# Transposing four quarters of the normalised tokens instead of seven Strassen-like factors, in the second half's set-up

## The diff under test

TensorE transposes the four quarters of a token pair in the steps `f` = 3 to 6. ScalarE copies each transposed quarter from PSUM back over the quarter in `xs`. GpSimd then makes the same four sums from the transposed quarters. In the steps `f` = 4 to 9 ScalarE and VectorE make the high and low parts of the seven factors from SBUF, in the order 0, 5, 3, 2, 1, 4, 6, two of them in step 8. Semaphores `xq_done`, `xq_raw`, `xq_hi` and `xq_lo` take the place of the counts of `xp_done`, `xp_hi` and `xp_lo` from 28 on.

```diff
+B11, B12, B22, B21 = range(4)
+QUARTER_IN = {3: B11, 4: B12, 5: B22, 6: B21}
+SPLIT_IN = {4: ((0, B11, 0),), 5: ((5, B22, 0),), 6: ((3, B21, 0),), 7: ((2, None, 1),), 8: ((1, None, 2), (4, None, 3)),
+            9: ((6, None, 4),)}
...
+        def token_quarter(t, q):
+            h, d = ((0, 0), (1, 0), (1, 1), (0, 1))[q]
+            return xs[t % 2][:, h, d * HALF:(d + 1) * HALF]
+        def token_source(t, j, q):
+            return token_quarter(t, B12 if j == 4 else q) if j in (0, 3, 4, 5) else ts[:, {2: 0, 1: 1, 6: 2}[j], :]
...
             def pair_sums(s, t):
-                pool.wait_ge(xs_ready, 8 * s + 2 * t + 2)
...
                 if t > 0:
-                    pool.wait_ge(xp_done, 28 * s + 7 * t)
+                    pool.wait_ge(xq_lo, 7 * t)
...
+                pool.wait_ge(xq_raw, 4 * t + B12 + 1)
                 nc.gpsimd.tensor_tensor(ts[:, 0, :], b12, b11, ALU.subtract).then_inc(ts_ready, 1)
+                pool.wait_ge(xq_raw, 4 * t + B22 + 1)
                 pool.wait_ge(ts_ready, made + 1)
                 nc.gpsimd.tensor_tensor(ts[:, 1, :], b22, ts[:, 0, :], ALU.subtract).then_inc(ts_ready, 1)
                 nc.gpsimd.tensor_tensor(b12, b22, b12, ALU.subtract).then_inc(ts_ready, 1)
+                pool.wait_ge(xq_raw, 4 * t + B21 + 1)
                 pool.wait_ge(ts_ready, made + 2)
                 nc.gpsimd.tensor_tensor(ts[:, 2, :], b21, ts[:, 1, :], ALU.subtract).then_inc(ts_ready, 1)
...
-            def pair_tokens_hi(s, t, j):
-                n = 28 * s + PROD * t + j
-                act.wait_ge(xp_done, n + 1)
+            def quarter_raw(t, q):
+                n = 4 * t + q
+                act.wait_ge(xq_done, n + 1)
+                copy(token_quarter(t, q), ps[:, 6 + n % 2, :]).then_inc(xq_raw, 1)
+            def split_hi(s, t, j, q, made):
+                if q is not None:
+                    act.wait_ge(xq_raw, 4 * t + q + 1)
+                else:
+                    act.wait_ge(ts_ready, 16 * s + 4 * t + made)
                 copy(xop_h[j][:, :, t * P:(t + 1) * P],
-                     ps[:, 6 + n % 2, :].rearrange("p (k m) -> p k m", k=KH)).then_inc(xp_hi, 1)
+                     token_source(t, j, q).rearrange("p (k m) -> p k m", k=KH)).then_inc(xq_hi, 1)
...
-            def pair_tokens_lo(s, t, j):
...
+            def split_lo(t, n, j, q):
+                dve.wait_ge(xq_hi, PROD * t + n + 1)
+                minus(xop_l[j][:, :, t * P:(t + 1) * P], token_source(t, j, q).rearrange("p (k m) -> p k m", k=KH),
+                      xop_h[j][:, :, t * P:(t + 1) * P]).then_inc(xq_lo, 1)
...
-            def pair_tokens(s, t, j):
...
+            def quarter_tokens(s, t, q):
+                n = 4 * t + q
+                if n >= 2:
+                    pe.wait_ge(xq_raw, n - 1)
                 pe.wait_ge(xs_ready, 8 * s + 2 * t + 2)
-                pe.wait_ge(ts_ready, 16 * s + 4 * t + (0, 2, 1, 0, 3, 0, 4)[j])
                 for k in range(KH):
-                    ins = pe.transpose(ps[:, 6 + n % 2, k * P:(k + 1) * P], src[j][:, k * P:(k + 1) * P], ident[:, :])
-                ins.then_inc(xp_done, 1)
+                    ins = pe.transpose(ps[:, 6 + n % 2, k * P:(k + 1) * P], token_quarter(t, q)[:, k * P:(k + 1) * P], ident[:, :])
+                ins.then_inc(xq_done, 1)
...
-                    if k == 1 and s + 1 < NS and m in PAIR_IN and 0 <= f - 3 < PROD:
-                        pair_tokens(s + 1, PAIR_IN[m], f - 3)
+                    if k == 1 and s + 1 < NS and m in PAIR_IN and f in QUARTER_IN:
+                        quarter_tokens(s + 1, PAIR_IN[m], QUARTER_IN[f])
```

More of the change, by code:

```diff
@@ L78 @@
 PAIR_IN = {1: 0, 2: 1, 4: 2, 5: 3}
+B11, B12, B22, B21 = range(4)
+QUARTER_IN = {3: B11, 4: B12, 5: B22, 6: B21}
+SPLIT_IN = {4: ((0, B11, 0),), 5: ((5, B22, 0),), 6: ((3, B21, 0),), 7: ((2, None, 1),), 8: ((1, None, 2), (4, None, 3)),
+            9: ((6, None, 4),)}
+SPLIT_COUNT = {f: sum(len(SPLIT_IN[e]) for e in SPLIT_IN if e < f) for f in SPLIT_IN}
 NORM_IN = {3: (0, 0), 4: (0, 1), 18: (1, 0), 19: (1, 1), 37: (2, 0), 38: (2, 1), 40: (3, 0), 41: (3, 1)}
@@ L280, in gated_cross_attention_ffn @@
         xp_hi, xp_lo = sem("xp_hi"), sem("xp_lo")
+        xq_done, xq_raw = sem("xq_done"), sem("xq_raw")
+        xq_hi, xq_lo = sem("xq_hi"), sem("xq_lo")
         fraw_in = [sem("fraw_in0"), sem("fraw_in1")]
@@ L469, in load_fraw @@
                 if c == 0 and s > 0:
-                    sp.wait_ge(xp_done, 28 * s + 21)
+                    sp.wait_ge(xq_lo, 21)
                 elif c == 1 and s == 0:
@@ L489, in load_xs @@
                 else:
-                    sp.wait_ge(xp_done, 28 * s + 7 * (t - 1))
+                    sp.wait_ge(xq_lo, 7 * (t - 1))
                 for h in range(2):
@@ L743, in pair_sums @@
                 if t > 0:
-                    pool.wait_ge(xp_done, 28 * s + 7 * t)
-                b11, b21 = xs[t % 2][:, 0, 0:HALF], xs[t % 2][:, 0, HALF:D]
-                b12, b22 = xs[t % 2][:, 1, 0:HALF], xs[t % 2][:, 1, HALF:D]
+                    pool.wait_ge(xq_lo, 7 * t)
+                b11, b12, b22, b21 = (token_quarter(t, q) for q in range(4))
                 made = 16 * s + 4 * t
+                pool.wait_ge(xq_raw, 4 * t + B12 + 1)
                 nc.gpsimd.tensor_tensor(ts[:, 0, :], b12, b11, ALU.subtract).then_inc(ts_ready, 1)
+                pool.wait_ge(xq_raw, 4 * t + B22 + 1)
                 pool.wait_ge(ts_ready, made + 1)
@@ L761, in weight_sums @@
                 elif s > 0:
-                    pool.wait_ge(xp_done, 28 * s + 28)
+                    pool.wait_ge(xq_lo, 28)
                 else:
@@ L1151, in _ @@
                         down_hi(s, n + 2)
-                    if more and m in PAIR_IN and 0 <= f - 3 < PROD:
-                        pair_tokens_hi(s + 1, PAIR_IN[m], f - 3)
+                    if more and m in PAIR_IN:
+                        if f in QUARTER_IN:
+                            quarter_raw(PAIR_IN[m], QUARTER_IN[f])
+                        for j, q, made in SPLIT_IN.get(f, ()):
+                            split_hi(s + 1, PAIR_IN[m], j, q, made)
         @block.vector
@@ L1579, in _ @@
                         add_down(s, m - 1, 2 + f)
-                    if more and m in PAIR_IN and 0 <= f - 3 < PROD:
-                        pair_tokens_lo(s + 1, PAIR_IN[m], f - 3)
+                    if more and m in PAIR_IN and f in SPLIT_IN:
+                        for e, (j, q, _) in enumerate(SPLIT_IN[f]):
+                            split_lo(PAIR_IN[m], SPLIT_COUNT[f] + e, j, q)
                     if more and n in NORM_IN:
@@ L1835, in quad @@
                 elif s > 0:
-                    pe.wait_ge(xp_lo, 28 * s + 28)
+                    pe.wait_ge(xq_lo, 28)
                     pe.wait_ge(y_free, y_count(s - 1, ND - 1, 1))
```

## What the kernel has to compute

```python
x = x + tanh(g_xattn[0]) * xattn(layernorm(x), ctx, ctx, Wq, Wk, Wv, Wo)
x = x + tanh(g_ffn[0]) * ffn(layernorm(x), W_gate, W_up, W_down)

def ffn(x, W_gate, W_up, W_down):      # W_gate, W_up: 2752 x 1024, W_down: 1024 x 2752
    up = x @ W_up.T
    gate = silu(x @ W_gate.T)
    return (gate * up) @ W_down.T
```

## Where the time went without the edit

| what | before |
|---|---|
| time, median of 3 runs | 1900.26 us (1899.02 to 1903.03) |
| profiled execution, its own time | 1900.98 us |
| span of the profile | 1899.2 us |
| TensorE matmul busy | 1887.4 us (99%) |
| VectorE busy | 1235.0 us (65%) |
| ScalarE busy | 825.8 us (43%) |
| GpSimd busy | 866.5 us (46%) |
| granted TensorE clock | 1.00 |
| TensorE share of the chain that ended last | 95% |
| from 1080 to 1245 us: busy TensorE, VectorE, ScalarE, GpSimd | 165.0, 119.8, 76.3, 22.3 us |

### One profiled run, no edit

The page is one execution under the profiler, slowest core; times in us unless marked ns, Lnnn a source line. Parts: engine busy times, 40 slices in busy tenths (PEclk is TensorE's granted clock), DMA queues, the critical chain, the costliest instruction groups (busy, mean ns, idle before and its releaser), DMA issues.

```text
span 1899.2 us, 27364 instructions
## 1 busy us (share of the span) xinstructions
PE 1887.4 (99%) x9346; PEld 1555.7 (82%) x9346; DVE 1235.0 (65%) x1716; ACT 825.8 (43%) x1947; POOL 866.5 (46%) x632
## 2 busy tenths in 40 slices
PE   9999999999999999999999999999999999999999
PEld 7888888888888788888888788888888888888887
DVE  7877887787787855555554767665555555546565
ACT  5863773683584533333332444443333333333333
POOL 1430440251255598888887311116666766630000
PEclk9999999999999999999999999999999999999999
DMA  6335326326324345354536876752323232267675
GB/s 212 90 130 172 104 65 246 98 62 233 119 79 172 118 143 186 138 193 147 181 140 216 301 242 205 243 177 75 120 101 110 84 118 103 89 212 251 213 227 182
DMA packets 127196, 298.78 MB, mean 157 GB/s; under 512 B 12672, under 2 KB 24448, under 8 KB 121728
## 3 DMA queue, kind: packets, MB, share of 16 engines
q1 hardware_dynamic: 126960, 297.45, 46.3%
q10 hardware_dynamic: 144, 0.13, 0.0%
HBM read 221.25 MB, written 71.57 MB: 154 GB/s over the span
## 4 chain that ended last, share of the span: by engine, by line
PE 95%; DMA 2%; POOL 2%; DVE 1%; issue 0%; ACT 0%; SPq 0%; POOLq 0%; DVEq 0%; ACTq 0%
PE ps L1592 28%; PE ps L1594 28%; PE ps L1593 28%; PE ps L1642 3%; PE ps L1633 2%; PE ps L1653 2%; PE ps L1634 2%; PE ps L1804 1%; DMA raw<-ws 1%; PE ps L1690 1%; PE ps L1815 1%; DMA ws<-dw 1%; DMA kv_raw<-in_wc 0%; DMA dw<-in_wd 0%; DVE bl L1160 0%
## 5 line engine op out<-in xcount | busy, mean ns | idle before, releaser
L1592 PE MATMUL ps<-xop_h,w_h 128*128 128x512 f32 x1208 | 471.8, 391 | 0.0
L1594 PE MATMUL ps<-xop_h,w_l 128*128 128x512 f32 x1208 | 470.1, 389 | 0.0
L1593 PE MATMUL ps<-xop_l,w_h 128*128 128x512 f32 x1208 | 470.0, 389 | 0.0
L1160 DVE TENSOR_TENSOR bl<-raw,bh 128x1024 fp32r<-128x1024 f32 x154 | 199.5, 1304 | 143.1 <-ACT bh L862 142.8
L1594 PEld LDWEIGHTS ps<-xop_h,w_l 128*128 128x128 f32 x1208 | 226.7, 188 | 47.1
L1592 PEld LDWEIGHTS ps<-xop_h,w_h 128*128 128x128 f32 x1208 | 226.8, 188 | 46.6 <-DVE cc L1405 0.3
L1593 PEld LDWEIGHTS ps<-xop_l,w_h 128*128 128x128 f32 x1208 | 226.8, 188 | 46.4
L862 ACT ACTIVATE bh<-raw 128x1024 fp32r<-128x1024 f32 x154 | 163.0, 1061 | 225.9 <-PE ps L1594 195.9
L1160 DVE TENSOR_TENSOR w_l<-fraw,w_h 128x512 fp32r<-128x512 f32 x130 | 135.4, 1042 | 185.9 <-ACT w_h L862 185.9
L1592 PE MATMUL ps<-bh 128*128 128x512 f32 x616 | 243.0, 395 | 2.1 <-DVE bl L1160 2.0
L1594 PE MATMUL ps<-bh,bl 128*128 128x512 f32 x616 | 240.1, 390 | 0.0
(11 more groups left out here) (158 smaller groups left out, 3408.6 us busy)
## 6 DMA issues: line engine op xcount, KB each, us to landing
fraw<-in_wf SPq DMA_DIRECT2D x42, 1024.0 KB, 5.2
raw<-hs SPq DMA_DIRECT2D x154, 256.0 KB, 3.1
hs<-hsum SPq DMA_DIRECT2D x22, 1280.0 KB, 5.8
raw<-ws SPq DMA_DIRECT2D x110, 256.0 KB, 4.0
wc_raw<-in_wc SPq DMA_DIRECT2D x44, 512.0 KB, 4.6
dw<-in_wd SPq DMA_DIRECT2D x11, 1024.0 KB, 7.7
hs<-hb SPq DMA_DIRECT2D x44, 256.0 KB, 2.1
raw<-in_wd SPq DMA_DIRECT2D x44, 256.0 KB, 4.1
```

Of the source, the lines that this page charges most:

```text
L1160: return nc.vector.tensor_tensor(out, whole, hi.bitcast(F32), ALU.subtract)
L1592: pe.matmul(out, w_hi_, m_h, start=first, stop=False, skip_group_check=goes_on)
L1593: pe.matmul(out, w_hi_, m_l, start=False, stop=False, skip_group_check=goes_on)
L1594: return pe.matmul(out, w_lo_, m_h, start=False, stop=last, skip_group_check=goes_on)
```

## A guess before measuring

TensorE, busy throughout the stretch, was taken to set the pace, with the added work off its path. Twelve groups of transposes fewer at 0.45 us save 5.4 us: 1900.3 - 5.4, about 1895.0 us, between 1892.3 and 1898.8.

## Measured

About level: a run takes 0.3% less time than it did.

The kernel after took 1895.62 us (median of 12 runs, 1893.40 to 1897.23), the kernel before 1901.24 us (median of 12, 1899.02 to 1903.77). The ratio is 0.997 with a 95% interval of 0.9962 to 0.9978: some 5.6 us less. The span of the profiled execution went from 1899.2 to 1893.5 us.

The account below looks back on a forecast made before the run.

Parts of the forecast that it names:

- What a group of transposes costs: TensorE, second half's token steps: four transposes of one factor cost about 0.45 us; twelve groups fewer save 5.4 us.
- Copies on ScalarE: 16 copies more, each under 1.06 us: at most 17 us, off the path, against 65.6 us of idle time.
- Contention of VectorE with GpSimd: Step 8: a split beside GpSimd takes 1.03 us, not 0.69; the step takes at least 3.4 us, overrun about 0.6.
- no stall: Step 8's overrun goes into the lead of the ring of three; no stall, or a few tenths of a microsecond.
- way to the other side: Contention stretches VectorE's splits in six steps to 18.8 us; TensorE stalls 2.5 us per pair: 1905 us; slower, 0.05.
- in-order wait on late sums: Within the 1905 us case: in-order engines waiting on GpSimd's late sums use up the lead before TensorE stalls.

## Review

### Why the prediction was right

**The main cause.** The kernel got 5.6 us faster (1901.24 to 1895.62 us, ratio 0.997) because TensorE makes twelve groups of four transposes fewer, in a stretch where TensorE is busy throughout and sets the pace. The stretch runs from the first transposes of the second half's tokens to that half's first gate/up matmul. With twelve useless groups put back into the changed kernel the time returned to 1899.89 us, ratio 0.9994 (0.9985 to 1.0003), and the stretch went from 178.0 to 183.5 us. With twelve groups left out of the old kernel and nothing else of the change, the kernel took 1893.93 us, and the stretch was 177.8 us, against 183.9 before and 178.0 after. So the transposes carry the gain; the copies, the splits from SBUF and the new semaphores, taken together, move the stretch by no more than some 0.3 us.

**What a group of transposes costs.** The prediction took 0.45 us, from the distance of matmuls in the same place of two neighbouring steps, and not the 0.60 us that the transposes' own row shows, nor four times the 0.27 us of one transpose. The runs showed 5.5 us for twelve when they were put back (0.46 us each), 5.87 us in the change itself (0.49 us each) and 6.1 us when they were left out of the old kernel (0.51 us each). The forecast was slightly low because the matmuls that stood for an undisturbed step were those right behind the transposes: nine in 2.08 us is 0.231 us each. In a step without transposes (in the trace before, from 1088.75 to 1091.47 us) twelve matmuls take 2.72 us, 0.227 us each. With those, a step of 3.2 us gives 0.48 us and 5.8 us in all.

**The forecast time.** 1895.0 us was forecast and 1895.62 measured. The gain of 5.4 us was worked out; that the time itself fits so closely is in part luck. The forecast started from a median of three runs, 1900.3 us, where twelve gave 1901.24, and the median after holds falls of the clock that the working did not have (last section).

**Copies on ScalarE.** At most 17 us in ScalarE's idle time, the prediction said. The trace after shows 16 copies in 9.6 us, and TensorE waits for none of them.

**Contention of VectorE with GpSimd.** The prediction expected it in step 8 (`f` = 8, the one step with two splits), with 1.03 us for a split of this size, and no stall. It was there, but elsewhere and larger: in steps 4 to 6, where GpSimd makes its sums, up to 1.79 us for a split from `xs` and 2.25 us for a `bl`; by steps 7 to 9 GpSimd was done, and those splits took 0.68 us. In the trace after, a split that began beside a sum of GpSimd's ended 0.56 us after that sum, and it takes 0.68 us alone; so it had got little done while the sum ran. The price was too low because it was the mean of a group whose splits range from the 0.68 us of a split alone to 1.78 us. The trace before has this spread (ns: least, median and most):

```profile
L1160 DVE TENSOR_TENSOR w_l<-fs,w_h x168: 678/920/1777, 621.0 to 1654.5; 128x512 fp32r<-128x512 f32 x168
```

That the contention cost nothing was right: with the sums cut to a sixteenth of their columns the splits from `xs` fell from 1283 to 690 ns and the stretch stayed at 178.1 us. The lead takes it up: operands are split two steps ahead, into a ring of three buffers. But the prediction's reason for expecting no stall priced step 8 alone (its way to the other side slowed all the steps, by the mean). That the steps in which the contention fell would hold was not worked out, and so was in part luck.

**The way to the other side.** The prediction put 1905 us on a GpSimd that makes VectorE late, so that TensorE stalls. Its mechanism exists, but one dose further on: with three of the four sums made twice the stretch grew by 5.0 us and the kernel took 1899.24 us, with TensorE's weight loads waiting 3.6 us for `bl` and 3.1 us for freed PSUM banks. The in-order wait on late sums, which the prediction named with it, did not occur. So the changed kernel is not far from that edge.

The Trainium skill, "SBUF — State Buffer", section "Who interferes with whom", says that a VectorE instruction with two SBUF inputs contends with a GpSimd instruction that reads SBUF, and that one with at most one SBUF input, outside the two-port modes, does not. The trace agrees: from SBUF the split took up to 1.79 us beside GpSimd and 0.68 us alone. The other half shows in the changed kernel's first half, whose token splits still read PSUM. VectorE in the timeline:

```profile
647.41 0.69 DVE L1191 TENSOR_TENSOR xop_l<-ps,xop_h 128x512 fp32r<-128x512 f32 x1 [0.37 <-ACT xop_h L883]
...
648.62 0.68 DVE L1191 TENSOR_TENSOR xop_l<-ps,xop_h 128x512 fp32r<-128x512 f32 x1
```

and GpSimd beside it:

```profile
646.59 1.29 POOL L788 TENSOR_TENSOR fs<-fraw 128x512 f32<-128x512 f32 x1 [16.81 <-DVE w_l L1191]
647.96 1.29 POOL L790 TENSOR_TENSOR fs<-fs,fraw 128x512 f32<-128x512 f32 x1
```

Neither engine slows the other there. The change moved the source of 28 splits from PSUM to SBUF and so opened them to this contention; the twelve in steps 4 to 6 met it. The splits of `bl`, whose inputs were in SBUF before the change too, were open to it all along (up to 2.30 us in the trace before).

### What to carry to other kernels

Where TensorE stands at 99% and its matmuls follow each other without a gap, moving linear work (sums) behind a transpose instead of in front of it saves the transposes of the sums; price a group by the distance between the matmuls around it in an undisturbed and a disturbed step, not by its own row. Before moving a VectorE operand from PSUM to SBUF, look at what GpSimd does in the same microseconds, price a split beside it by what GpSimd's instruction still has to run plus the split's own time, not by the mean of a mixed group, and compare the slack of the ring with the stretched times: here making three of GpSimd's four sums twice was enough to lose 5.0 of the 5.9 us by which the stretch had shortened. Compare a stretch from one marked instruction to another where whole times differ by less than what the rest of the program scatters.

### What was not expected of the hardware

TensorE's clock fell for a few microseconds in one of the six profiled executions, far from the change. In the profiled execution of the changed kernel, TensorE idled 1.86 us in the first half's set-up, waiting for a split, and its matmuls then came at a slower pace (timeline of TensorE):

```profile
629.61 0.40 PE L1625 MATMUL ps<-xop_h,w_l 128*128 128x512 f32 x1
631.87 0.66 PE L1835 MATMUL ps<-ident,t 128*128 128x128 f32 x4 [1.86 <-DVE xop_l L1191]
632.28 0.57 PE L1623 MATMUL ps<-xop_h,w_h 128*128 128x512 f32 x1
632.65 0.63 PE L1624 MATMUL ps<-xop_l,w_h 128*128 128x512 f32 x1
633.08 0.63 PE L1625 MATMUL ps<-xop_h,w_l 128*128 128x512 f32 x1
```

They start 0.43 us apart (632.65 to 633.08) where 0.23 us is usual, and the granted clock from 633 to 635 us is 0.50 (1.2 of 2.4 GHz); from 636 us on it is 1.00 again. The kernel before idled 1.83 us at the same place and its clock stayed at 1.00, and so did those of the four other profiled executions, behind 1.80 to 1.86 us. So the length of the idle time alone does not decide it. The last gate/up matmul of the first half came 1.5 us later in this execution than before (1050.1 against 1048.6 us, last starts of the high-by-high matmuls), though the programs are the same up to there.

Every run has its mean granted clock on record, to three decimals. The run with the fall above has 0.999; a run with 1.000 had none of this size. Sorted by it:

| kernel | runs at 1.000 | median us | runs at 0.998 or 0.999 | median us |
|---|---|---|---|---|
| before | 13 | 1900.78 | 8 | 1903.43 |
| after | 4 | 1894.16 | 8 | 1895.96 |
| after, twelve groups put back | 8 | 1899.46 | 3 | 1902.55 |
| before, twelve groups left out | 4 | 1893.88 | 1 | 1896.55 |
| after, sums of 32 columns | 4 | 1893.76 | 1 | 1896.40 |
| after, three sums made twice | 10 | 1899.16 | 1 | 1900.68 |

Between runs at 1.000, the kernels with twelve groups left out and with small sums lie 0.3 and 0.4 us below the kernel after, not 1.7 and 1.85; the one with groups put back lies 5.3 us above it and the one with sums made twice 5.0 us, close to what their stretches say. The kernel before lies 6.6 us above it, where the stretch shortened by 5.9. So most of the 1.7 and 1.85 us goes with a fall of the clock: in eight of the twelve runs of the kernel after the mean is below 1.000. With four runs in some cells this is not exact. Where it fell in the runs without a trace is not known, and what decides whether it falls was not tried.

A second source lies early in the first half's down product: TensorE waits there for a `bl` whose `raw` comes late by DMA. Before and after:

```profile
1076.61 0.50 PE L1592 MATMUL ps<-bh 128*128 128x512 f32 x1 [2.00 <-DVE bl L1160]
1076.78 0.50 PE L1623 MATMUL ps<-bh 128*128 128x512 f32 x1 [1.04 <-DVE bl L1191]
```

With twelve groups left out of the old kernel this wait was 0.47 us, with small sums one of 0.65 us came in its place at 1058 us. In the execution with the fall of the clock this wait was 1.0 us shorter than before; it took up much of the 1.5 us that the fall had cost, and so the stretches of before and after begin only 0.2 us apart.
